# Rotary row maxima over two PSUM banks, and a re-ordered two-point attention

### What does this kernel compute?

```
# third sublayer: 16 heads of 8 features, keys and values are the same tensor kv
q, kv = rotary(x @ Wq) * 8 ** -0.5, rotary(x @ Wkv)
att = einsum('bmd,bnd->bmn', q, kv)             # 1024 x 1024 for each of 2 x 16 heads
out = einsum('bij,bjd->bid', softmax(att), kv)  # softmax needs the maximum of each row
...
# sixth and eighth sublayer, the same weights
h = gelu(butterfly(x @ W_exp + b_exp) + up_bias)        # 128 -> 512
y = butterfly(h) @ W_con + b_con + down_bias            # 512 -> 128
...
# seventh sublayer: attention over an axis of length 2, the two sequences, 16 heads of 8
q = einsum('tbm,mhd->tbhd', x, q_weight)
w = softmax(-|q[t] - q[s]|**2 * 8 ** -0.5, over s)
y = (w applied to x A, then v_weight) @ out_w.T + out_b
```

### What does the change do?

Rotary part: the banks 0 and 1 of the rotation of three now form a pair. When the two entries that fall on them are both `s1` and their maxima lie in neighbouring columns, one reduction reads both banks (128x1024) and writes two columns of maxima; the third bank keeps a reduction of its own. The plan issues a second `s1` at once after one that fills half of a pair. The array of maxima has a new order of columns, and the reduction that negates them reads it by that order.

Two-point part: the projection of step 0 is issued in the middle of the last output products of the first feed-forward, and VectorE takes its distances before it adds those outputs to X. The norms of the groups at places 2 and 3 are applied by ScalarE and not by VectorE. The steps of the four-fold loop are written out in another order, in which the distances of the next step stand ahead of the weighting or the residuals of earlier ones. The first half of the second feed-forward's first hidden products stands ahead of the transposes of the last step. GpSimd computes all four inverse deviations first and adds the two biases then.

Of long blocks of removed lines, which stand in the kernel before, only the first are shown.

```diff
@@ -343,7 +343,7 @@
         ROT1 = BIG[:, 23296:23552].rearrange("p (q h d) -> p q h d", q=2, h=HB)
         ROT2 = BIG[:, 23552:23808].rearrange("p (q h d) -> p q h d", q=2, h=HB)
         AOT0 = BIG[:, 23040:23552]
-        MX = BIG[:, 23808:23936].rearrange("p (b i a c) -> p b i a c", b=2, i=NI, a=HG)
+        MX = BIG[:, 23808:23936]
         NM = BIG[:, 23936:23968].rearrange("p (i a) -> p i a", i=NI)
         RES = BWQ.rearrange("p (q h d) -> p q h d", q=2, h=HB)
         NREC = BIG[:, 23968:24000].rearrange("p (c i a) -> p c i a", c=2, i=GROUP)
@@ -415,8 +415,11 @@
             per = len(firsts) // (NU * NC)
             done = [0]
+            def half_filled():
+                return sum(e[0] in ("s1", "os", "bo") for e in plan) % 3 == 1
             def first(upto):
-                while done[0] < min(upto, len(firsts)):
+                while done[0] < len(firsts) and (done[0] < upto or (half_filled() and plan[-1][0] == "s1")):
                     plan.append(firsts[done[0]])
                     done[0] += 1
@@ -476,6 +479,21 @@
         def d_bank(n):
             return bank((0, 1, 6)[n % 3])
+        def d_pair(n):
+            return PS[:, 0:2 * BANK].rearrange("p (o s) -> p o s", o=2)
+        def max_column(e):
+            _, u, i, h, c = e
+            return 64 * (u % 2) + 8 * i + 4 * (h // 2) + 2 * c + h % 2
+        D_ORDER = sorted(D_AT, key=lambda e: D_AT[e])
+        def paired(n):
+            if n % 3 != 0 or n + 1 >= len(D_ORDER):
+                return False
+            a, b = D_ORDER[n], D_ORDER[n + 1]
+            return a[0] == b[0] == "s1" and max_column(b) == max_column(a) + 1
         def d_left_before(n):
             return n - 2
@@ -1290,25 +1308,40 @@
                     pe.wait_ge(xt_ready[6], NG)
                 ln_transposes(k_ln, BF_ORDER[q], 7, XN, q)
+            def two_point_projection(n):
+                pe.wait_ge(xt_ready[6], 2 if n < 2 else NG)
+                if n == 0:
+                    pe.wait_ge(sw_ready, 3)
+                if n >= 2:
+                    pe.wait_ge(so_ready, n - 1)
+                for b in range(NB):
+                    for i in range(2):
+                        T = b * NI + 2 * n + i
+                        last = mm(bank(2 * (n % 2) + b)[:, 2 * D * i:2 * D * i + 2 * D],
+                                  XNT[:, P * T:P * T + P], SQZ, start=True, stop=True)
+                last.then_inc(sz_psum, 1)
+            def hidden(f, q, cs):
+                n = f * NG + q
+                g = BF_ORDER[q]
+                pe.wait_ge(xt_ready[5 + 2 * f], q + 1)
+                if n == 0:
+                    pe.wait_ge(ls_masked, NT)
+                for c in cs:
+                    if n == 0 and c == 2:
+                        pe.wait_ge(x_ready[5], NT - 1)
+                    if n == NG and c % 2 == 0:
+                        pe.wait_ge(so_ready, NS - 1 + c // 2)
+                    if n >= 1:
+                        pe.wait_ge(bf_h_ready, BFC * (n - 1) + c + 1)
+                    mm(bank(c), W1[:, P * c:P * c + P], XNT[:, BANK * g:BANK * g + BANK],
+                       start=True, stop=True).then_inc(bf_h_psum, 1)
             def butterfly_ffn(f):
                 k_ln = 5 + 2 * f
-
-                def hidden(q):
...
                 def outputs(q):
                     n = f * NG + q
@@ -1322,16 +1355,23 @@
                         pe.wait_ge(x_ready[k_ln + 1], GROUP * (q - 1))
                     pe.wait_ge(bf_h_ready, BFC * (n + 1))
                     for t in range(GROUP):
+                        if n == NG - 1 and t == GROUP // 2:
+                            two_point_projection(0)
                         for c in range(BFC):
                             last = mm(bank(5 + q % 2)[:, P * t:P * t + P], HT[:, q % 2, c, P * t:P * t + P],
                                       W2[:, c, :], start=(c == 0), stop=(c == BFC - 1))
                     last.then_inc(bf_y_psum, 1)
-                hidden(0)
+                if f == 0:
+                    hidden(0, 0, range(BFC))
+                else:
+                    hidden(1, 0, range(BFC // 2, BFC))
                 butterfly_tokens(f, 1)
                 for q in range(NG):
                     if q + 1 < NG:
-                        hidden(q + 1)
+                        hidden(f, q + 1, range(BFC))
                     if q + 2 < NG:
                         butterfly_tokens(f, q + 2)
                     if f == 0:
@@ -1340,44 +1380,43 @@
                     outputs(q)
             def two_point_attention():
-                def project(n):
-
...
+                def transposes(n):
                     pe.wait_ge(so_ready, n + 1)
-                    if n == 0:
+                    if n >= 1:
                         pe.wait_ge(x_ready[6], NT)
                     if n >= 2:
                         pe.wait_ge(so_left, n - 1)
                     for k in range(4):
                         last = nc.tensor.transpose(bank(4 + n % 2)[:, P * k:P * k + P], SO[:, n % 2, k // 2, k % 2, :], ident)
                     last.then_inc(so_psum, 1)
-                    if n == NS - 1:
-                        butterfly_tokens(1, 0)
+                def sums(n):
+                    if n == 0:
+                        pe.wait_ge(x_ready[6], NT)
+                    else:
+                        pe.wait_ge(x_ready[7], 4 * n)
                     pe.wait_ge(so_left, n + 1)
-                    if n >= 1:
-                        pe.wait_ge(x_ready[7], 4 * n)
                     for k in range(4):
                         last = mm(bank(6)[:, P * k:P * k + P], SOT[:, n % 2, P * k:P * k + P], SWT[:, 1, :],
                                   start=True, stop=True)
                     last.then_inc(sy_psum, 1)
+                two_point_projection(1)
+                two_point_tokens(2)
+                transposes(0)
+                two_point_tokens(3)
+                sums(0)
+                two_point_projection(2)
+                transposes(1)
+                sums(1)
+                two_point_projection(3)
+                transposes(2)
+                sums(2)
+                butterfly_tokens(1, 0)
+                hidden(1, 0, range(BFC // 2))
+                transposes(3)
+                sums(3)
             butterfly_ffn(0)
             two_point_attention()
@@ -1735,24 +1774,37 @@
                         act.wait_ge(so_ready, n - 1)
                     nc.scalar.copy(SPX[:, n % 2].rearrange("p i c -> p (i c)"), bank(2 * (n % 2))).then_inc(sz_first, 1)
-                first(0)
-                evac_xt(6, BF_ORDER[2], 7, 2)
-                for n in range(NS):
+                def exponentials(n):
                     act.wait_ge(sd_ready, n + 1)
-
                     nc.scalar.activation(SE, SDD, ACT.Exp, scale=-(DH ** -0.5)).then_inc(se_ready, 1)
-                    if n == 1:
-                        evac_xt(6, BF_ORDER[3], 7, 3)
...
+                def transposed(n):
                     act.wait_ge(so_psum, n + 1)
                     if n >= 2:
                         act.wait_ge(sy_psum, n - 1)
                     nc.scalar.copy(SOT[:, n % 2, :], bank(4 + n % 2)).then_inc(so_left, 1)
+                first(0)
+                act.wait_ge(xn_ready[6], 2 * GROUP)
+                layer_norm_finish(6, BF_ORDER[2])
+                exponentials(0)
+                first(1)
+                evac_xt(6, BF_ORDER[2], 7, 2)
+                layer_norm_finish(6, BF_ORDER[3])
+                transposed(0)
+                exponentials(1)
+                evac_xt(6, BF_ORDER[3], 7, 3)
+                first(2)
+                transposed(1)
+                exponentials(2)
+                first(3)
+                layer_norm_finish(7, BF_ORDER[0])
+                transposed(2)
+                exponentials(3)
                 evac_xt(7, BF_ORDER[0], 7, 0)
+                load_table(ACT.Gelu)
+                transposed(3)
             butterfly_ffn(0)
             two_point_attention()
@@ -2161,8 +2213,10 @@
                     dve.wait_ge(d_left, D_AT[("s1", u, i0 + GROUP - 1, HG - 1, 1)] + 1)
                     if m >= NC:
                         dve.wait_ge(maxrow_ready, m - NC + 1)
-                    nc.vector.tensor_reduce(NM[:, i0:i0 + GROUP], MX[:, u % 2, i0:i0 + GROUP], AX.X, ALU.max,
-                                            negate=True).then_inc(nm_ready, 1)
+                    lo = 64 * (u % 2) + 8 * i0
+                    nc.vector.tensor_reduce(NM[:, i0:i0 + GROUP].rearrange("p i (r k) -> p (i r) k", r=2),
+                                            MX[:, lo:lo + 8 * GROUP].rearrange("p (n c k) -> p n k c", c=2, k=2), AX.X,
+                                            ALU.max, negate=True).then_inc(nm_ready, 1)
                 for e in PLAN:
                     kind, u = e[0], e[1]
@@ -2170,8 +2224,14 @@
                     if kind == "s1":
                         _, _, i, h, c = e
                         n = D_AT[e]
```

(121 more changed lines are left out.)

1 line of the change is left out of this document (removed).

### What does the profiler show before the change?

One profiled execution on the slowest core, in us unless ns is written; L12 is line 12 of the kernel. 1 busy time (PEld: TensorE's weight loads), 2 busy tenths in 40 slices (PEclk: granted clock), 3 DMA queues, 4 the chain that ended last, 5 costly groups with the idle time before them and its releaser, 6 DMA issues. The chain is left out here.

```text
span 1139.6 us, 19001 instructions
## 1 busy us (share of the span) xinstructions
PE 994.4 (87%) x6123; PEld 585.2 (51%) x6123; DVE 839.6 (74%) x2086; ACT 704.3 (62%) x1244; POOL 524.9 (46%) x818
## 2 busy tenths in 40 slices
PE   6988999997899998677999999999999846688878
PEld 4467888755678876453222222232222235566656
DVE  5665765526676655999899999989999569687562
ACT  3657876634578774243488888878897822454343
POOL 1155654404566442464556637874541334503331
PEclk9989999997999999897599999999999978899979
DMA  6734221503342202000000001111110000000001
GB/s 189 238 138 145 77 91 55 190 32 111 112 141 83 74 1 70 0 2 0 1 2 1 1 20 38 49 46 56 38 41 17 1 27 0 1 1 1 1 0 38
DMA packets 50408, 60.56 MB, mean 53 GB/s; under 512 B 2154, under 2 KB 46098, under 8 KB 49812
## 3 DMA queue, kind: packets, MB, share of 16 engines
q1 hardware_dynamic: 50324, 59.51, 16.1%
HBM read 40.56 MB, written 18.94 MB: 52 GB/s over the span
## 5 line engine op out<-in xcount | busy, mean ns | idle before, releaser
L2174 DVE TENSOR_REDUCE BIG<-PS 128x1 f32<-128x512 f32 x512 | 319.3, 684 | 22.8 <-PE PS L1115 21.3
L1621 ACT ACTIVATE MID<-PS 128x1024 f32<-128x1024 f32 x193 | 192.0, 1025 | 36.5 <-PE PS L1125 34.8
L1115 PE MATMUL PS<-MID 64*128 64x512 bf16 x512 | 165.8, 405 | 6.8 <-DVE BIG L2174 2.7
L1125 PE MATMUL PS<-MID 64*128 64x512 bf16 x512 | 125.6, 386 | 2.8 <-ACT MID L1621 2.1
L1115 PEld LDWEIGHTS PS<-MID 64*128 64x128 bf16 x512 | 38.3, 94 | 172.5 <-DVE BIG L2174 149.4
L1139 PE MATMUL PS<-MID,BIG 128*32 128x512 f32 x772 | 114.3, 608 | 0.2
L859 PEld LDWEIGHTS PS<-BIG,MID 128*128 128x128 f32 x832 | 97.3, 192 | 6.4 <-issue 3.8
L830 PE MATMUL PS<-BIG,XNT 128*128 (+4 forms) x256 | 100.0, 513 | 0.0
L2401 POOL TENSOR_TENSOR MID<-MID 128x256 f32<-128x256 f32 x64 | 51.0, 797 | 105.3 <-ACT MID L1451 97.8
L859 PE MATMUL PS<-BIG,MID 128*128 (+1 forms) x832 | 98.1, 275 | 0.0
L1469 ACT COPY MID<-PS 128x512 f32<-128x512 f32 (+3 forms) x128 | 58.0, 506 | 51.1 <-PE PS L849 51.1
(11 more groups left out here) (331 smaller groups left out, 2243.6 us busy)
## 6 DMA issues: line engine op xcount, KB each, us to landing
skew<-MID SPq DMA_DIRECT2D x16, 1024.0 KB, 4.8
MID<-skew SPq DMA_DIRECT2D x16, 1024.0 KB, 5.4
BIG<-sums SPq DMA_DIRECT2D x2, 2048.0 KB, 11.8
MT<-in_L_ffn_up_weights SPq DMA_DIRECT2D x5, 512.0 KB, 3.6
NW<-in_L_ffn_down_weights SPq DMA_DIRECT2D x5, 512.0 KB, 3.7
BIG<-sums SPq DMA_DIRECT2D x4, 512.0 KB, 4.7
BIG<-sums SPq DMA_DIRECT2D x2, 1024.0 KB, 7.4
NW<-in_L_ffn_up_weights SPq DMA_DIRECT2D x4, 512.0 KB, 3.5
```

The lines of the kernel that those rows point to most:

```text
L1115: mm(d_bank(D_AT[e]), Q1T[u % 2][rows, h // 2, P * i:P * i + P], KT[u % 2][rows, h // 2, BANK * c:BANK * c + BANK], start=True, stop=True) ...
L1125: last = mm(slot[:, BANK * k:BANK * k + BANK], KT[u % 2][rows, r, P * j:P * j + P], Q2T[rows, r, BANK * c:BANK * c + BANK], start=True, st ...
L1621: nc.scalar.activation(PSLOT[n % NP], slot, ACT.Exp).then_inc(a_left, 1)
L2174: nc.vector.reduce_max(MX[:, u % 2, i, h, c:c + 1], d_bank(n), AX.X).then_inc(d_left, 1)
```

### How long did it take before?

| | |
|---|---|
| time, median of 3 | 1145.56 us (1142.42 to 1145.87) |
| the profiled execution's time, and its span | 1141.37 us, 1139.6 us |
| busy over the span: PE, DVE, ACT, POOL | 87%, 74%, 62%, 46% |
| granted TensorE clock, mean | 0.946 |
| rotary attention, first to last `s1` and `pv` | about 531 to 905 us of the span |
| last butterfly outputs, two-point attention, second feed-forward | about 1069 to 1139.6 us |

### What did the forecast say?

The prediction took VectorE to set the pace of the rotary attention. From 1145.6 us it took 6 us for the rotary part and 5 for the two-point part, giving 1134.6; it predicted 1135 us, between 1123 and 1146.

### Faster or slower?

The kernel now needs 1.2% more time.

The changed kernel takes 1159.16 us (median of four, 1153.37 to 1161.19) where the kernel before takes 1145.7 us: a ratio of 1.0116, 95% interval 1.0092 to 1.014. It is slower by some 13 us. The profiled execution, the quickest of the four, has a span of 1151.6 us against 1139.6, with the same mean granted clock, 0.946.

What follows compares the result with a forecast made beforehand.

Steps and rivals of the forecast that it cites:

- VectorE sets the pace of the rotary part: Rotary attention: VectorE's 512 reductions are busy 319.3 us of 374, and it waits only 22.8 us before them.
- the next instruction starts 1.13 us after a reduction of 1024 columns: Rotary part: a reduction of 1024 comes every 1.13 us instead of 1.20, for about 170 pairs, 12 us less on VectorE.
- the 6 us of new waits: Rotary part: refilling paired banks gives back 6 us of the 12 us saved, so the stage gains 6.
- 12 us of saved work: Rotary part: about 170 pairs save 0.07 us each on VectorE, 12 us less.
- The fit with no work in the way: Rotary part: a pair's two products take 0.39 us, which just fits the 0.60 us refill with the hand-over.
- The rival that the prediction named: Rotary part: 170 pairs each wait 0.15 us or more for their second bank, 25 us against 12; about 1154 us; slower 0.12.
- The two-point part: Two-point part: an earlier projection and half of the first hidden products moved into later waits gain 5 us, against longer ScalarE work.
- the last norm on ScalarE brings the projection behind it forward by some 4 us: Two-point part: with the last norm on ScalarE, the projection that needs it starts some 4 us earlier.
- moving half of the hidden products forward gains more: Two-point part: half of the first hidden products move into later waits, counted within the 5 us gain.

### Why was the prediction wrong?

The prediction was 1135 us, between 1123 and 1146, and faster. The change made the kernel slower, by a ratio of 1.0116 (1.0092 to 1.014); 1159.16 us lies outside the range.

**The main cause.** Reducing banks 0 and 1 as a pair means that they are waited for and handed back together, and this takes away the slack with which TensorE's one stream of work kept VectorE fed. With single reductions, and all else as in the changed kernel, the ratio to the kernel before was 1.0012; with single reductions that were only waited for and handed back in pairs it was 1.0123, some 13 us more. That isolates the coupling, without any reduction over two banks.

**That VectorE sets the pace of the rotary part held for the kernel before, not for the changed one.** With the banks coupled, one reduction in place of two saves 11 us of VectorE's work per execution. It came out as 1.3 us (368.4 to 367.1 us from first to last reduction), and as nothing in the times (ratios 1.0123 and 1.0116), because once the banks were coupled, the score products were what came last. A saving on an engine counts only while its next input is already there.

**That the next instruction starts 1.13 us after a reduction of 1024 columns, instead of 1.20 after two of 512, for about 170 pairs, was right.** In the changed kernel's trace one starts at 704.84 and the next reduction at 705.97, and there are 168 of them: 168 x 0.065 = 11 us less work. Their mean duration is 1220 ns, and that of the single reductions 686 ns. For another operation, an fp32 addition, the Trainium skill ("VectorE: DVE Perf Modes", section "The TRN2 errata — SBUF-src ops pay a fixed extra latency per instruction") has the formula (N+151)/0.96 ns and 691 ns at N = 512; at N = 1024 the formula gives an estimated 1224 ns. The reductions of this trace come close to both.

**The step that failed is the 6 us of new waits: they were 25 us.** The forecast had set 6 us of waits for refilling a pair against 12 us of saved work. Counted from the start of one VectorE instruction to the start of the next, which also holds the 0.09 us of overlap that is lost at each wait, the time beyond the unhindered pace rose by 25 us: 20 us at the reductions and 5 us behind the instructions that scale the value sums. So 25 us of waits stand against 11 saved, which is the 14.4 us that the rotary part grew by. The forecast had seen that a pair has one single reduction, 0.60 us, to be refilled in, and that value products, 1.07 us, don't fit ahead of it, but it had counted neither how often that happens nor what it costs. Three things were missing:

- The fit with no work in the way has no slack at all. In the changed kernel 136 times a pair, a single reduction and the next pair follow each other with nothing between them on VectorE. In 102 of these the refill began within 0.1 us of the hand-back, and the next pair started a median of 0.61 us after the single reduction. In the other 34 it started later than 0.60 us by 12.3 us in all.
- The single bank suffers as well. Its window is the pair's 1.13 us, and a value product, a transposed score and the product itself up to the reduction's start take more: 1.0 + 0.2 + 0.4 = 1.6 us. The waits before single reductions, 22.9 us for 176 of them, were as large as those before the pairs, 19.2 us. Not all of that is coupling: with single reductions in the new order the same bank was already waited for 17.8 of the 29.0 us. With the value products moved behind the pairs' products, the waits before pairs fell to 7.5 us, those before singles rose to 35.3, and the time did not move (ratio 1.012 against 1.0116).
- The new order of TensorE's work was taken as free. With it and single reductions, the part took 358.1 us against 352.7 in one trace each; the times (ratio 1.0012, 0.9991 to 1.0034) don't show that it costs anything.

**The rival that the prediction named, each pair waiting for its second bank, is what happened,** nearly in its size: it had 25 us of waits against 12 saved, and 1154 us. Its reason was half right. It put the waits on the pair's second bank alone, where they fall on the singles too. That the 25 us came out alike is in part luck. At a chance of 0.12 it was priced low. The trace of before gave it more weight: there VectorE, with up to two filled banks, 1.2 us of work, in hand when one was freed, already waited 22.8 us. Of its 90 waits over 0.02 us, 70 (17.5 us) were for a score product issued directly behind value products, and the other 20 (5.2 us) for one directly behind transposes. A change that halves the 1.2 us for two banks in three could only lengthen them.

**The two-point part was mis-sized: 5 us forecast, 2.0 us in the trace of that part alone and 2.6 us in the changed kernel's,** and a ratio of 1.0002 (0.9986 to 1.0018) when timed alone. That the last norm on ScalarE brings the projection behind it forward by some 4 us was right: it started 14.2 us after the addition of the third butterfly output, 3.9 us sooner than the 18.0 of before. The rest, that moving half of the hidden products forward gains more, was not. At the addition of the last step's residual 1.1 us of the 3.9 were left, and at the end of the part 2.6. The weighting of the last step ended at 1112.58, but its transposes ran only at 1116.72, behind half of the hidden products (the first products of the second feed-forward), which took 3.76 us for four where the other half took 1.88. Busy time by stretch in the changed kernel (length, then the busy time of PE, PEld, DVE, ACT and POOL, PEclk, DMA share, GB/s):

```profile
1104.00:1109.00 5.00, 1.44 (x8) 0.78 (x6) 4.76 (x24) 2.23 (x5) 3.26 (x7) 1.00 0.00 0
1109.00:1113.00 4.00, 2.73 (x12) 2.36 (x12) 3.83 (x10) 1.25 (x3) 1.58 (x3) 0.62 0.00 0
1113.00:1117.00 4.00, 3.86 (x7) 1.67 (x8) 0.17 (x1) 1.58 (x3) 0.00 (x0) 0.53 0.00 0
1117.00:1121.00 4.00, 3.23 (x18) 2.02 (x16) 1.60 (x6) 3.62 (x8) 1.28 (x1) 1.00 0.00 0
```

TensorE was busy 1.44 us of the five before 1109, and its granted clock was 0.62 and then 0.53 in the eight us that followed, near the lower level of 1.2 GHz. In the next four, behind 3.86 us of work in four, it was 1.00. The Trainium skill says in "TensorE: Matmul & The Clock Gate", section "Part 1: The HAM clock gate (the "warmup" mystery)", that a gate passes half of the clock's pulses after idleness and all of them after work; the trace agrees. The half of the products that was moved forward to fill a wait thus ran at half speed, and stood ahead of work that the chain needed.

**What stays open.** Waiting for both banks, with each handed back by itself, made the rotary part 6.6 us longer, and this was measured and not explained. The second bank of a pair is then also needed 0.60 us after its hand-back and not 1.20, but of the 52 waits ahead of pairs in that trace only 11, 1.2 us together, were for a second product issued more than 0.1 us behind the first. With the value products of six key tiles in eight left out, the kernel with pairs took 1156.44 us and the one with single reductions 1135.57. Most of these 21 us go with a lower granted clock. By an estimate from the two traces the rotary part would be 4 us longer with pairs at full clock, where it is 9 us longer with all value products. So value products in the way are not the whole cost of the coupling. No run holds the clock fixed.

### What carries over to other kernels?

Before merging two buffers into one instruction, count what the feeding engine has to do between hand-back and next need, its longest other item included, and compare it with the work that the consumer still has in hand: here 1.2 us became 0.6 us for two banks in three, with items of 1.07 us in the stream. A small saving per instruction (0.065 us) is lost as soon as one in four of these hand-overs is late by a few tenths of a microsecond. If the longest item fits into no window, its place in the order only chooses who waits: with the value products moved from ahead of the pairs to behind them, the waits went from 19.2 and 22.9 us to 7.5 and 35.3.

### What did the runs show of the hardware?

Taking work away from TensorE can slow the rest of it: with six value products in eight left out, the granted clock of a 60 us stretch of the rotary part was 0.84 with pairs and 0.96 with single reductions, where the changed kernel had 1.00. In a part at half clock the two products of a refill took 0.61 us where they take 0.39 at full clock. A change that makes TensorE wait more can thus also make its next answers slower: over the whole rotary part these two kernels had 0.83 and 0.89. With all value products in place the effect was small, 0.951 before and 0.947 after.

VectorE's queued reductions of one bank (128x512) took 0.684 us each and followed each other every 0.598 us; those of two banks (128x1024) took 1.220 us and were followed after 1.13 us. One instruction in place of two saved 0.065 us, where the durations alone suggest 0.15.
